# History chunks prefilled with the table's last row, gathers that skip ids of that row, and no copy of the table

**Trace summary.** One profiled execution on the slowest core, in us unless ns is written; L12 is line 12 of the kernel. 1 busy time (PEld: TensorE's weight loads), 2 busy tenths in 40 slices (PEclk: granted clock), 3 DMA queues, 4 the chain that ended last, 5 costly groups with the idle time before them and its releaser, 6 DMA issues.

```text
span 1145.0 us, 24230 instructions
## 1 busy us (share of the span) xinstructions
PE 1043.4 (91%) x7362; PEld 704.1 (61%) x7362; DVE 621.3 (54%) x1756; ACT 754.8 (66%) x1812; POOL 848.2 (74%) x883
## 2 busy tenths in 40 slices
PE   2058989999999999999999999999999999989798
PEld 1044656766676667666766667666766676657443
DVE  6056656466637673667466655656365646555211
ACT  0187897588848784888677876777477757766111
POOL 7578777777777777777777777777777777777771
PEclk9998999999999999999999999999999999989899
DMA  9851111111121111111111111111111111115631
GB/s 164 88 120 37 28 29 28 45 27 45 27 46 29 45 28 30 45 42 29 29 29 29 29 30 29 28 28 28 31 29 28 29 28 29 28 28 73 133 26 8
DMA packets 52448, 47.57 MB, mean 42 GB/s; under 512 B 19233, under 2 KB 36866, under 8 KB 52178
## 3 DMA queue, kind: packets, MB, share of 16 engines
q0 software_dynamic: 28240, 29.94, 16.7%
q1 hardware_dynamic: 21562, 12.57, 4.2%
q10 hardware_dynamic: 2504, 3.33, 1.0%
HBM read 45.37 MB, written 3.23 MB: 42 GB/s over the span
## 4 chain that ended last, share of the span: by engine, by line
PE 66%; POOL 16%; issue 7%; DMA 6%; ACT 4%; ACTq 1%; DVE 1%; POOLq 0%; SPq 0%; DVEq 0%
PE ps L573 23%; POOL emb L415 14%; PE ps L536 13%; PE ps L548 11%; DMA embT<-in_L_rec_item_emb 4%; PE ps L558 4%; PE ps L582 4%; PE ps L524 4%; PE ps L706 3%; POOL parts L415 2%; PE ps L598 2%; ACT idT L835 2%; DMA parts<-in_L_rec_item_emb,cat_x 1%; ACT h L854 1%; PE ps L757 1%
## 5 line engine op out<-in xcount | busy, mean ns | idle before, releaser
L415 POOL DMA_INDIRECT emb<-spare,istage x776 | 750.5, 967 | 243.9 <-issue 234.3
L573 PE MATMUL ps<-h,A2s 128*128 128x400 f32 x1024 | 407.1, 521 | 8.6 <-ACT h L871 7.5
L854 ACT ACTIVATE h<-ps,qbias 128x200 f32<-128x200 f32 x1024 | 353.8, 433 | 77.0 <-PE ps L536 75.7
L1133 DVE TENSOR_TENSOR oh_lo<-ps,idT 100x1024 bf16<-100x1024 bf16 x256 | 176.5, 689 | 237.4 <-PE ps L548 229.9
L573 PEld LDWEIGHTS ps<-h,A2s 128*128 128x128 f32 x1024 | 179.1, 195 | 106.5 <-issue 22.4
L548 PEld LDWEIGHTS ps<-oh_hi,oh_lo 100*128 100x128 bf16 x2048 | 180.2, 130 | 80.1 <-issue 66.2
L536 PE MATMUL ps<-embT,wq 64*128 64x200 f32 x2048 | 215.7, 348 | 12.9 <-issue 9.2
L548 PE MATMUL ps<-oh_hi,oh_lo 100*128 100x98 bf16 x2048 | 217.6, 286 | 3.6 <-ACT cnt L864 3.5
L871 ACT ACTIVATE h<-ps,vecT 128x400 f32<-128x400 f32 x256 | 153.8, 601 | 83.4 <-PE ps L573 83.2
L536 PEld LDWEIGHTS ps<-embT,wq 64*128 64x128 f32 x2048 | 173.9, 190 | 49.3 <-issue 28.1
L864 ACT ACTIVATE cnt<-ps 128x392 bf16<-128x392 f32 x256 | 129.3, 505 | 61.5 <-PE ps L548 53.2
(11 more groups left out here) (167 smaller groups left out, 500.3 us busy)
## 6 DMA issues: line engine op xcount, KB each, us to landing
emb<-spare,istage POOLq DMA_INDIRECT x776, 2.5
spare<-in_L_rec_item_emb ACTq DMA_DIRECT2D x8, 384.0 KB, 12.7
embT<-in_L_rec_item_emb SPq DMA_DIRECT2D x6, 448.0 KB, 21.6
cnt<-in_L_rec_item_emb SPq DMA_DIRECT2D x6, 448.0 KB
Sc<-srow SPq DMA_DIRECT2D x128, 3.1 KB
parts<-in_L_rec_D SPq DMA_DIRECT2D x1, 2048.0 KB, 12.0
parts<-in_L_rec_D POOLq DMA_DIRECT2D x1, 1280.0 KB, 7.0
parts<-in_L_rec_A SPq DMA_DIRECT2D x2, 256.0 KB, 6.1
```

The source lines that it names most:

```text
L415: pool.indirect_dma_start(out=dst, out_offset=None, in_=table, in_offset=bass.IndirectOffsetOnAxis(ap=idx, axis=0)).then_inc(done, 16)
L573: i = mm(z2, A2s[:, c, :], h1[:, j % 2, c, :], start=(c == 0), stop=(c == HK - 1))
L854: i = nc.scalar.activation(h1[:, j % 2, m, L * h:L * h + L], ps[:, BZ1 + 2 * (j % 2) + h, L * m:L * m + L], ACT.Relu, bias=bias)
L1133: i = v.tensor_tensor(oh[0:LH, j % 2, :, :].rearrange("l v (m d) -> l v m d", d=2), kiota[0:LH, comp, 0:n].rearrange("l (m d) -> l m d", d ...
```

**Timings so far.**

- time, median of 3 runs: 1147.03 us (1145.96 to 1147.74)
- profiled execution, its own time: 1146.78 us
- its span: 1145.0 us
- mean granted TensorE clock: 0.983
- TensorE matmul busy: 1043.4 us, 91%
- GpSimd busy: 848.2 us, 74%
- ScalarE busy: 754.8 us, 66%
- VectorE busy: 621.3 us, 54%
- chain that ended last: PE 66%, POOL 16%, issue 7%, DMA 6%, ACT 4%

**Computes.**

```python
item_g = _gather_group(item_emb, item_cat)
target_video = item_g[:, 0]
hist_emb = item_emb[0][hist_ids]                 # 512 x 200 x 64, ids beyond the table read row 12499
q = jnp.broadcast_to(target_video[:, None, :], hist_emb.shape)
attn_in = jnp.concatenate([q, hist_emb, q - hist_emb, q * hist_emb], axis=-1)
score = _mlp3(attn_in, A1, a1, A2, a2, A3, a3)[..., 0]
...
hist_att = (w[..., None] * hist_emb).sum(1)
author_pool = _mean_pool(item_emb[1][hist_author_ids], maskf)
tag_pool = _mean_pool(item_emb[7][hist_tag_ids], maskf)
base = jnp.concatenate([user_g, item_g, ctx_g, u_num, i_num, c_num, hist_att, author_pool, tag_pool,
                        target_video * hist_att, target_video - hist_att], axis=-1)
# three cross layers and a three layer MLP on base, then one output per user
```

**Change tried.** The scratch copy of the table and the per-partition clamp go. The last row is loaded once into lrow on all partitions (two DMAs); before each group of four chunks is gathered, ScalarE writes that row over the group in emb (fill), 7 times a block, 112 times in all. The gathers read the table itself with a bound of V - 2, so that an index of V - 1 is skipped and the filled row stays. GpSimd waits for the fill of a group, which ScalarE does right after it has copied the transposed group to embT, where it used to wait for the transposes alone.

```diff
--- before.py
+++ after.py
@@ -105,9 +105,7 @@
         idT = sb("idT", [P, 2, 2 * B * 2, 2], BF16)
         hidx = sb("hidx", [P, 2, HC], U32)
         istage = sb("istage", [P, 2, 2, CH], U32)
-        cap_i = sb("cap_i", [P, 1], I32)
-        cap = sb("cap", [P, 1])
-        spare = nc.dram_tensor("spare", [V + P, E], F32).ap()
+        lrow = sb("lrow", [P, 2 * E])
         qT = sb("qT", [P, HALF])
         qbias = sb("qbias", [P, HK, 2, HALF])
         attS = sb("attS", [P, 2, PB])
@@ -221,8 +219,8 @@
         ids_ok = sem("ids_ok")
         a1_ok = sem("a1_ok")
         hidx_ok = sem("hidx_ok")
-        cap_ok = sem("cap_ok")
-        copied = sem("copied")
+        ld_lrow = sem("ld_lrow")
+        filled = sem("filled")
         setT = sem("setT")
         setE = sem("setE")
         idE = sem("idE")
@@ -295,9 +293,6 @@
             assert 512 * g < 2 * L * (p + 2) and 512 * g >= 2 * L * (p + 1)
         assert SPREAD + PB // 4 < PAIRS
         SOFT = 15
-        NCOPY = 8
-        CROWS = V // (NCOPY * P) * P
-        C0 = 12
         assert 2 * SG * E * NT * 3 <= 2 * NHI * 3 * E and 6 * QL <= (NHI * 3 * E // 2) // NSL * NT
 
 
@@ -401,7 +396,6 @@
             pool.memset(ident[:, :], 0.0).then_inc(consts, 1)
             pool.memset(sel[0:32, :, :], 0.0).then_inc(consts, 1)
             pool.iota(iota_i, pattern=[[1, P]], base=0, channel_multiplier=0).then_inc(consts, 1)
-            pool.iota(cap_i[:, :], pattern=[[0, 1]], base=V - 1, channel_multiplier=1).then_inc(cap_ok, 1)
             pool.wait_ge(consts, 3)
             pool.affine_select(out=ident[:, :], in_=ident[:, :], compare_op=ALU.not_equal, fill=1.0, base=0,
                                pattern=[[-1, P]], channel_multiplier=1).then_inc(consts, 1)
@@ -411,6 +405,11 @@
                                compare_op=ALU.not_equal, fill=1.0, base=0,
                                pattern=[[-1, PB], [-PB, 2], [0, E]], channel_multiplier=1).then_inc(consts, 1)
 
+            def gather_known(dst, idx, done):
+                pool.indirect_dma_start(out=dst, out_offset=None, in_=item_emb[0],
+                                        in_offset=bass.IndirectOffsetOnAxis(ap=idx, axis=0),
+                                        bounds_check=V - 2, oob_is_err=False).then_inc(done, 16)
+
             def gather(dst, table, idx, done):
                 pool.indirect_dma_start(out=dst, out_offset=None, in_=table,
                                         in_offset=bass.IndirectOffsetOnAxis(ap=idx, axis=0)).then_inc(done, 16)
@@ -422,23 +421,21 @@
 
 
 
-            def gather_block(b, u, first):
+            def gather_block(b, u):
                 pool.wait_ge(staged, b + 1)
                 pool.sem_inc(turns, 1)
                 for c in range(CH):
-                    if not first and c % 4 == 0:
-                        pool.wait_ge(emb_t, TG * (b - 1) + c // 4 + 1)
+                    if c % 4 == 0:
+                        pool.wait_ge(filled, TG * b + c // 4 + 1)
                         pool.sem_inc(turns, 1)
-                    if first and c == C0:
-                        pool.wait_ge(copied, 16 * (NCOPY + 2))
                     for h in range(2):
-                        gather(emb[:, c, E * h:E * h + E], item_emb[0] if first and c < C0 else spare, istage[:, u, h, c:c + 1], got[c])
-
-            gather_block(0, 0, True)
+                        gather_known(emb[:, c, E * h:E * h + E], istage[:, u, h, c:c + 1], got[c])
+
+            gather_block(0, 0)
             with pool.Fori(1, NBLK - 1, 2) as b:
-                gather_block(b, 1, False)
-                gather_block(b + 1, 0, False)
-            gather_block(NBLK - 1, 1, False)
+                gather_block(b, 1)
+                gather_block(b + 1, 0)
+            gather_block(NBLK - 1, 1)
 
             pool.wait_ge(pl_ok, Q)
             pool.wait_ge(cat_ok, 1)
@@ -774,6 +771,14 @@
         @block.scalar
         def _(act):
 
+            for h in range(2):
+                act.dma_start(lrow[:, E * h:E * h + E], item_emb[0, V - 1:V, :].to_broadcast([P, E])).then_inc(ld_lrow, 16)
+
+            def fill(g):
+                c0, c1 = 4 * g, min(4 * g + 4, CH)
+                nc.scalar.activation(emb[:, c0:c1, :], lrow[:, :].unsqueeze(1).to_broadcast([P, c1 - c0, 2 * E]),
+                                     ACT.Copy).then_inc(filled, 1)
+
             def rows(dst, n, src):
                 act.dma_start(vrow[dst:dst + n, :], src).then_inc(ld_vec, 16)
             rows(R_CW, 3 * KT, cross_w.rearrange("v (k p) -> (v k) p", p=P))
@@ -796,15 +801,6 @@
                 act.dma_start(Wn[18:19, E * n:E * n + E], bias.rearrange("(a n) -> a n", a=1)).then_inc(ld_vec, 16)
                 col += d
 
-            act.wait_ge(ld_ids, 32)
-            for n in range(NCOPY):
-                r = slice(CROWS * n, CROWS * (n + 1))
-                act.dma_start(spare[r, :].rearrange("(p b) e -> p (b e)", p=P),
-                              item_emb[0, r, :].rearrange("(p b) e -> p (b e)", p=P)).then_inc(copied, 16)
-            r = slice(CROWS * NCOPY, V)
-            act.dma_start(spare[r, :], item_emb[0, r, :]).then_inc(copied, 16)
-            act.dma_start(spare[V:V + P, :], item_emb[0, V - 1:V, :].to_broadcast([P, E])).then_inc(copied, 16)
-
             def first_part(n):
 
                 act.wait_ge(ld_tab[n], 32 if n >= NSL - 1 else 16)
@@ -844,6 +840,8 @@
                     act.wait_ge(att_ok, PB * (b - 1))
                 w = min(512, CH * P - 512 * g)
                 nc.scalar.activation(embT[:, u, 512 * g:512 * g + w], ps[:, BTR, 0:w], ACT.Copy).then_inc(embT_ok, 1)
+                if not (isinstance(b, int) and b == NBLK - 1):
+                    fill(g)
 
             def relu1(b, j):
                 s = PB * b + j
@@ -930,6 +928,9 @@
                     if tags and p < Q - 1:
                         ids_out(1, p)
 
+            act.wait_ge(ld_lrow, 32)
+            for g in range(TG):
+                fill(g)
             act.wait_ge(consts, 5)
             for r in (32, 64):
                 nc.scalar.activation(sel[r:r + 32, :, :], sel[0:32, :, :], ACT.Copy).then_inc(sel_ok, 1)
@@ -1011,14 +1012,12 @@
                 dve.wait_ge(setT, n_set[0])
                 return k
 
-            dve.wait_ge(cap_ok, 1)
-            chain(v.tensor_copy(cap[:, :], cap_i[:, :]))
             k = set_out()
             v.tensor_copy(hidx[:, :, 0:GR], ps[:, k, 0:2 * P].rearrange("p (h c) -> p h c", c=P)[:, :, 0:GR]).then_inc(setE, 1)
             dve.wait_ge(setE, 1)
-            v.tensor_scalar(istage[:, 0, :, 0:C0], hidx[:, :, 0:C0], float(V - 1), None, ALU.min)
-            v.tensor_scalar(istage[:, 0, :, C0:CH], hidx[:, :, C0:CH], cap[:, 0:1], None, ALU.min).then_inc(staged, 1)
-            v.tensor_scalar(istage[:, 1, :, :], hidx[:, :, CH:2 * CH], cap[:, 0:1], None, ALU.min).then_inc(staged, 1)
+            for u in range(2):
+                v.tensor_scalar(istage[:, u, :, :], hidx[:, :, CH * u:CH * u + CH], float(V - 1), None,
+                                ALU.min).then_inc(staged, 1)
 
             dve.wait_ge(ld_w, 48)
             v.tensor_tensor(A1hd[:, :], A1d[:, 1, :], A1d[:, 2, :], ALU.subtract)
@@ -1198,7 +1197,7 @@
                 dve.wait_ge(emb_t, TG * (b + 1))
                 src = hidx[:, :, CH * (b + 2):CH * (b + 3)] if isinstance(b, int) else \
                     hidx[:, :, bass.ds(CH * (b + 2), CH)]
-                v.tensor_scalar(istage[:, u, :, :], src, cap[:, 0:1], None, ALU.min).then_inc(staged, 1)
+                v.tensor_scalar(istage[:, u, :, :], src, float(V - 1), None, ALU.min).then_inc(staged, 1)
 
             def pool_out(k, bank=BX):
```

**Forecast.** The prediction took GpSimd's gathers as the bound: 1147 us, less about 22 us for the vanished copy wait and long gathers net of a later start, gives about 1125 us, range 1108 to 1175 us.

**Effect.** Run time went up by 3.3%.

| | before | after |
|---|---|---|
| time, median | 1146.49 us (1144.74 to 1147.74) | 1185.28 us (1182.52 to 1189.14) |
| ratio to before | | 1.033 (95% interval 1.0303 to 1.0356) |
| span of the profiled execution | 1145.0 us | 1180.7 us |
| mean granted TensorE clock | 0.983 | 0.971 |
| GpSimd busy | 848.2 us | 887.3 us |

The kernel became 3.3% slower. The page of the kernel after: the shares of the chain that ended last, by engine and by line, and the costliest groups that answer to the earlier trace rows, with the new fills.

What follows compares the result with a forecast made beforehand.

Steps and rivals of the forecast that it cites:

- That GpSimd, not the busiest engine, sets the end: Whole kernel: the end follows GpSimd's gathers rather than TensorE, so GpSimd's end comes 20 to 24 us earlier.
- The cost of one gather: GpSimd's gather loop: 0.94 us plus a 0.30 us gap, about 1.25 us each, 1085 us for 868 gathers.
- the way to the other side: Gathers on GpSimd: a bound makes each one dearer, so the kernel gets slower; chance of slower by over 0.2%: 0.25.
- The rival: Bounded gathers on GpSimd: 0.1 us more on each of 800, 80 us, about 1205 us; chance of slower 0.25.
- the prediction's own sum: Whole kernel: 1147 us before, less 22 us on GpSimd, about 1125 us.
- Does the skipping pay for itself on GpSimd?: History gathers: if skipped rows make gathers cheaper, TensorE and the tail bind near 1110 us; no separate chance given.
- The wait for the table copy, 7.8 us: GpSimd's gather stretch: the 7.8 us stall waiting for the table copy is removed.
- Long gathers, 18 us, to vanish with the DMA traffic: GpSimd's gathers: about 18 us from those longer than 0.944 us; removes most of the DMA traffic that can stretch them.
- 2 us before the first gather: Start of GpSimd's work: loading the last row and the first fill add about 2 us.
- TensorE starts some 20 us sooner: Start of TensorE: its table slices took 41.7 us beside the copy, so without it TensorE starts some 20 us sooner.
- ScalarE hides the fills: Block loop: 112 fills cost ScalarE about 62 us, 3.9 us a block, mostly hidden since it is busy 66%.

**Why the prediction was wrong.**

The main cause: a gather that carries a bound takes GpSimd 0.997 us instead of 0.944 us, and GpSimd sets the pace. With the bound alone put on the kernel before, skipping nothing, the time rose from 1146.69 to 1187.88 us; with it on half of the gathers, to 1166.54 us. 800 x 0.053 us are 42 us, more than everything that the change saved. A second step failed beside it: 18 us of unusually long gathers were to vanish, and 3 us did.

- **That GpSimd, not the busiest engine, sets the end: right.** The end came 35.7 us later in the profiled executions, and the last history gather started 35.6 us later (1035.05 to 1070.66 us). The chain that ended last went from 16% to 66% GpSimd. With the bound alone on half and on all of the gathers GpSimd had 19.6 and 40.1 us more of work and waiting for the copy, and the time rose by 19.9 and 41.2 us, so nothing absorbed it. The other direction, that less work on GpSimd would bring the end forward as far, no run shows: in the kernel before the chain runs through TensorE for long stretches (66%) and reaches the history gathers first at 728.6 us.
- **The cost of one gather: the step that failed.** The prediction took 1.25 us from one gather to the next as unchanged and named a dearer bounded gather only as the way to the other side, with a chance of 0.25 and "no row prices it". It is 1.30 us: the instruction grew by 0.053 us, the gap of 0.30 us did not. This term was set to zero and measured +42 us. The rival guessed 0.1 us a gather, 80 us in all, and 1205 us; the size was half of that. With the measured price the prediction's own sum gives 1125 + 42 = 1167 us; of the other 18 us to the measured 1185 us, 15 and 2 us are the two steps below that also missed.
- **Does the skipping pay for itself on GpSimd? No.** A gather took a median of 997 ns whether about three rows in four were skipped (29.94 - 10.07 MB is 77,600 of 102,400 rows of 256 bytes) or none. This agrees with the Trainium skill, "DMA: Bandwidth & Descriptors", section "SWDGE vs HWDGE vs iDMA": "SWDGE is "software" because a Q7 core runs C++ to compute the descriptor bytes" of such a DMA. GpSimd's time goes into preparing the transfer, and the bytes saved do not give it back; how the bound is tested inside no run here shows.
- **The wait for the table copy, 7.8 us: right.** It is gone.
- **Long gathers, 18 us, to vanish with the DMA traffic: wrong.** They stayed. The 800 gathers exceeded their median by about 16 us in sum (mean 1.017, median 0.997 us), against 19 us before: 15 us of the sum that did not come. The traffic of the gathers was not their cause: with their queue's packets at 6.8% of the DMA engines' time the excess was 16 us, at 16.7% it was 19 us, and at 72.6%, in the kernel after without its bound, again 19 us (774.5 us for 800 at a median of 0.944). Most of the excess falls in the first 130 us of the span; its cause stays open.
- **2 us before the first gather: 4.0 us.** It started at 14.95 instead of 10.94 us. GpSimd waited 3.7 us for the first fill. That is 2 us more than the sum had.
- **TensorE starts some 20 us sooner: right in kind, 28 us in size, and worth nothing.** Its first layer-1 matmul started at 40.1 instead of 68.5 us. In the kernel after this was not on the path: TensorE reached the gathers earlier and waited 45.7 us for them over the span, 7.3 us before.
- **ScalarE hides the fills: right.** They cost it 64.2 us (62 forecast). The 105 fills of the loop, with GpSimd's waits for them, added to the kernel before left it at 1145.89 against 1146.66 us, ratio 0.9996 (0.9972 to 1.0021).

So the list of costs and savings was right up to one term left at zero, the bound, and one saving that did not come, the long gathers. What the change removed was 7.8 us of waiting and 3 us of long gathers; what it put on the same engine was 4 us at the start and 42 us in the loop.

**What to carry to other kernels.**

Count what sets the pace per instruction, and price every option of that instruction before what it may skip: here 53 ns on each of 800 gathers outweighed two thirds of the gathered bytes saved, because bytes were not the limit. An early start of the busiest engine is worth nothing if it then waits for the engine that feeds it. And before a copy that looks like overhead is dropped, ask what it spreads: without it and without skipping, some three rows in four came from one row of the table and the kernel took 1210 us, 63 us more than before.

**What the runs showed of the hardware that I had not expected.**

- An indirect gather of 128 rows takes GpSimd 0.944 us without a bound and 0.997 us with one, whether no row or some 97 of 128 (77,600 over 800 gathers) are skipped. With a bound on every other gather the bounded ones took 1.006 us.
- Ahead of each bounded gather the chain shows one more small instruction of GpSimd's sequencer in the gap, 0.03 us, and the gap stays 0.30 us. The chain of the kernel with the bound on every other gather (line 419; line 415 is the plain one), in order of time:

```profile
499.82 1.01 POOL emb L419
500.83 0.30 issue
501.14 0.94 POOL emb L415
502.08 0.02 issue
502.11 0.03 POOLq L419
502.13 0.25 issue
502.38 1.01 POOL emb L419
```

- Rows that are skipped still leave the count of the queue's packets as it was: 28240 in both, 10.07 MB instead of 29.94 MB, and the time of these packets fell from 16.7% to 6.8% of 16 engines' span.
- Many reads of one row are slow: with about three rows in four of each gather on one shared row of the table, the median landing was 9.7 us instead of 2.4 us, the queue's packets took 72.6% of the engines' time instead of 16.7%, and other queues' transfers were held up with them (3.1 KB of scores: up to 18.7 us in the chain). It is the shared address, and not reading a table in place of the scratch, as far as the feature gathers of the kernel before tell. They read their tables without a bound, with ids clamped to the last row. The three windows hold item features 4 to 6 (ids drawn up to about 12500, so within the table), item feature 7 from the same tensor (ids up to about 100000, so mostly the last row), and the context features (mostly the last row too). Each line gives the window, its length, busy time of PE, PEld, DVE, ACT and POOL, granted clock, DMA share and GB/s:

```profile
1085.00:1097.00 12.00, 11.05 (x45) 5.61 (x44) 3.96 (x24) 1.79 (x3) 9.19 (x10) 1.00 0.15 27
1099.00:1104.00 5.00, 5.00 (x19) 2.66 (x18) 1.20 (x7) 0.60 (x1) 3.78 (x5) 1.00 0.57 27
1104.00:1120.00 16.00, 15.75 (x49) 7.71 (x49) 1.80 (x7) 2.28 (x4) 12.04 (x14) 1.00 0.49 27
```

  At the same 27 GB/s the DMA engines are busy 15% with mostly different rows, and 57% and 49% with mostly one row. The bounded history gathers agree: they read the video table, skip only its last row, and land in 2.4 us. The direct test, history gathers from the scratch with a single last row, was not run.
